# Attention of a two-layer transformer block rebuilt with heads on partitions and four 32-row groups; loads packed; expert groups of two, one and one sequences

## The chip, the cores and the metric

The kernel runs on all 8 cores of one Trainium2 chip. Each core works alone on 4 of the 32 sequences; the cores exchange nothing. The metric is the device time in microseconds of the slowest core. The engines of a core are TensorE (PE, with its weight loads PEld), VectorE (DVE), ScalarE (ACT), GpSimd (POOL) and SyncE (SP), which issues the DMAs.

## What is computed

Two layers over `x` (32 sequences of 128 positions, 128 features) with a context of the same shape. Layer 0 is cross attention (16 heads of 8, rotary position on Q and K, softmax over all 128 keys) and a mixture of 8 experts of which two count; layer 1 is cross attention in a window of 64 earlier keys and a quantised feed-forward. All is float32, except the feed-forward of layer 1, whose operands are small integers. Cut to its core:

```python
x = x + _L0_xattn_ref(_layernorm(x), ctx, ctx, Wq, Wk, Wv, Wo)      # rope, 16 heads, softmax
x = x + _L0_ffn_ref(_layernorm(x), Wg, bg, W1, b1, W2, b2)          # sum of comb[n, e] * (relu(x@W1+b1)@W2+b2)
x = x + _L1_xattn_ref(_layernorm(x), ctx, ctx, q_w, q_b, ...)       # keys q-64 .. q only
x = x + _L1_ffn_ref(_layernorm(x), W1, b1, W2, b2)                  # ternary weights, 8 bit activations, gelu
```

## The kernel before

Positions are on the 128 partitions, features along the free dimension. A unit `u` is one sequence of one layer, u = 4 * layer + sequence, eight units on a core. Every engine has its order written out by hand at the end of its block; each step waits on semaphores that the step before it raises. There is no loop: the order on PE interleaves the units with the experts.

A unit goes like this. `normalise` (L977) makes `xn`, PE turns it (L540), ACT copies it. `project_kv` (L558) makes K and V, `project_q` (L567) Q. DVE rotates Q and K in three operations (`rotate`, L1002 to L1005, and `rotated`, L1014). To keep float32 accuracy in bf16 products, each head's 8 numbers are split into high, middle and low bf16 parts, laid side by side in a slot of 64 (`high_parts` and `middle_again` on ACT, L837 and L845; `rest`, `middle_parts`, `low_parts` on DVE, L1025, L1031, L1036). PE turns the slots, two heads a transpose (`turn_qk`, L584), and ACT copies them to `QKT` (L851). `scores` (L600) computes queries by keys for a quarter of the heads (4) on 64 contract rows; DVE takes the row maxima (`maxima`, L1045), splits them in two bf16 parts, PE turns these (L610). `scores_turned` then computes keys by queries (L624) and adds, head by head, minus the maximum of each query through the selection matrix `pick` (L626), which in layer 1 also brings the mask. ACT takes the exponential (`exps`, L865). `weighted` (L639) multiplies with V, whose column of ones gives the denominators, four heads at a time on four groups of 32 columns. `turn_o` (L648), `divide` (L1072), `turn_on` (L653), `project_out` (L660) and `residual` (L1081) end the unit.

The experts run for the groups `GROUPS` of sequences (0), (1, 2) and (3): `moe_hidden` (L705), `moe_relu` (L898), `moe_out` (L723), `moe_add` (L1134), eight experts each. The bias b2 is brought by a transpose of the gates (L719) and a product (L721). The feed-forward of layer 1 is `ffn_*`. POOL takes the power -0.5 for every norm (`norm_eps` L443, `inverse_std` L451), sets constants (L439), makes the ternary weights (L483 to L492), and adds biases (`output_bias` L499, `biased` L506). `keep_warm` (L532) puts products on ones, whose result nobody reads, into PE's order: nine at the start and 26 later. PSUM is eight fixed banks with a fixed use.

Of the kernel before, what the change touches and what calls it, by code (L numbers as in the profile page):

```python
# [5 lines left out]
F32 = mybir.dt.float32  # L6
# [10 lines left out]
B = B_ALL // NCORES  # L17
# [5 lines left out]

GROUPS = ((0, 1), (1, 2), (3, 1))
NG, G = len(GROUPS), max(n for _, n in GROUPS)
GROUP_OF = [g for g, (_, n) in enumerate(GROUPS) for _ in range(n)]


GATES_TURN = 2
ADDS = E + 2  # L30
# [8 lines left out]

SLOT = 64
ROWS = 6 * DH
SPARE = SLOT - ROWS
SLOT_KEYS = S - SPARE
Q_HIGH, K_HIGH = slice(2, 5), slice(0, 3)
BOTH_HIGH, BOTH_MID = 2, 5
Q_MID, K_MID = 1, 3
Q_LOW, K_LOW = 0, 4


UNITS = 2 * B


TURNS = [
    ("qk", 0, 0), ("qk", 0, 1), ("qk", 1, 0), ("max", 0, 0), ("qk", 1, 1), ("max", 0, 1), ("qk", 2, 0),
    ("max", 1, 0), ("qk", 2, 1), ("max", 1, 1), ("max", 2, 0), ("qk", 3, 0), ("max", 2, 1), ("qk", 3, 1),
    ("max", 3, 0), ("max", 3, 1), ("qk", 4, 0), ("qk", 4, 1), ("max", 4, 0), ("max", 4, 1), ("qk", 5, 0),
    ("qk", 5, 1), ("max", 5, 0), ("qk", 6, 0), ("max", 5, 1), ("qk", 6, 1), ("max", 6, 0), ("max", 6, 1),
    ("qk", 7, 0), ("qk", 7, 1), ("max", 7, 0), ("max", 7, 1),  # L60
]

MAX_ASIDE = (0,1,6,7)
QUARTERS = 4
SCORE_BANKS = 2


SCORES = [
    ("max", 0, 0), ("max", 0, 1), ("max", 0, 2), ("max", 0, 3), ("turned", 0, 0), ("turned", 0, 1),
    ("max", 1, 0), ("max", 1, 1), ("turned", 0, 2), ("turned", 0, 3), ("max", 1, 2), ("max", 1, 3),  # L70
    ("max", 2, 0), ("max", 2, 1), ("turned", 1, 0), ("turned", 1, 1), ("max", 2, 2), ("turned", 1, 2),
    ("turned", 1, 3), ("max", 2, 3), ("turned", 2, 0), ("turned", 2, 1), ("max", 3, 0), ("max", 3, 1),
    ("turned", 2, 2), ("turned", 2, 3), ("max", 3, 2), ("max", 3, 3), ("turned", 3, 0), ("turned", 3, 1),
    ("turned", 3, 2), ("turned", 3, 3), ("max", 4, 0), ("max", 4, 1), ("max", 4, 2), ("max", 4, 3),
# [3 lines left out]
    ("turned", 6, 2), ("turned", 6, 3), ("max", 7, 0), ("max", 7, 1), ("max", 7, 2), ("max", 7, 3),  # L78
    ("turned", 7, 0), ("turned", 7, 1), ("turned", 7, 2), ("turned", 7, 3),
]  # L80
BIAS_ROWS = 3


def build(nc, t, out):
# [1258 lines left out]
```

## Time and profile before

| | |
|---|---|
| median of 3 runs | 191.56 us (188.76 to 192.54) |
| span of the profiled execution, slowest core | 189.5 us |
| spans of the 8 cores | 171.1 to 189.5 us |
| mean granted TensorE clock of the cores | 0.756 to 0.880 |
| busy: PE, DVE, ACT, POOL | 178.1, 92.3, 88.3, 32.1 us |
| instructions | 3564 |

The profiled execution is one run of the program; busy time is the time in which an engine executed an instruction. A granted clock of 1.0 is 2.4 GHz and 0.5 is 1.2 GHz; a mean between them is a stretch in which both occurred. PE's matmuls are pipelined, so the start of the next is a better measure of what one takes than its own duration.

### The profile page before, as it was taken

What the parts mean: (1) busy time and instruction counts of PE and PEld (TensorE: products, weight loads), DVE (VectorE), ACT (ScalarE), POOL (GpSimd) and SP (SyncE); (2) the same over time, 40 slices, a digit from 0 to 9 for tenths busy, and PEclk for the clock granted to TensorE, in tenths of its full rate; (3) what the DMA queues carried; (4) which work ended last, traced back from release to release, by engine and by line L of the source; (5) the groups of instructions that cost most, each with busy time, mean ns of one, the idle gap of its engine ahead of it and who ended that gap; (6) DMA issues with size and microseconds to landing.
All of it is one profiled execution on the core that took longest, in us unless ns stands there. A gap on an engine that the chain in (4) does not pass through costs nothing.

```text
span 189.5 us, 3564 instructions; the slowest of 8 cores (171.1 to 189.5 us)
## 1 busy us (share of the span) xinstructions
PE 178.1 (94%) x1235; PEld 112.3 (59%) x1235; DVE 92.3 (49%) x335; ACT 88.3 (47%) x197; POOL 32.1 (17%) x74
## 2 busy tenths in 40 slices
PE   7479999999999999999999999999999999999663
PEld 2236656555465787688776777865545655545231
DVE  1377853530244065267466445694435114706982
ACT  3056655443433446357453446674323542148462
POOL 8171300009600041010000040004000002002200
PEclk9975965555555599999999969998555555855999
DMA  4899800000000000000000000000000000000000
GB/s 80 203 260 318 280 12 0 0 3 2 0 3 0 0 0 3 0 0 5 0 0 0 3 3 0 0 5 0 0 3 0 0 3 0 0 0 5 2 28 28
DMA packets 4666, 5.93 MB, mean 31 GB/s; under 512 B 1437, under 2 KB 3752, under 8 KB 4392
## 3 DMA queue, kind: packets, MB, share of 16 engines
q1 hardware_dynamic: 4648, 5.70, 10.8%
q8 instruction: 10, 0.16, 0.3%
q14 instruction: 8, 0.07, 0.2%
HBM read 5.44 MB, written 0.26 MB: 30 GB/s over the span
## 4 chain that ended last, share of the span: by engine, by line
PE 86%; DVE 4%; DMA 3%; ACT 2%; issue 1%; POOL 1%; SPq 1%; POOLq 0%; DVEq 0%
PE S_ps L626 13%; PE S_ps L624 13%; PE H_ps L705 9%; PE Y_ps L723 9%; PE O_ps L639 7%; PE S_ps L600 7%; PE T_ps L584 6%; PE S_ps L596 3%; PE P_ps L558 3%; PE O_ps L648 3%; DMA X<-in_x 3%; PE O_ps L660 2%; PE P_ps L567 2%; SPq L386 1%; PE O_ps L653 1%
## 5 line engine op out<-in xcount | busy, mean ns | idle before, releaser
L626 PE MATMUL S_ps<-mT,pick_max 128*128 128x128 bf16 x128 | 33.7, 263 | 0.0
L624 PE MATMUL S_ps<-QKT 64*128 64x128 bf16 x128 | 33.2, 260 | 0.0
L865 ACT ACTIVATE PT<-S_ps 128x512 f32<-128x512 f32 x32 | 19.1, 596 | 28.2 <-PE S_ps L626 28.2
L1045 DVE TENSOR_REDUCE nmax<-S_ps 128x4 f32<-128x512 f32 x32 | 21.6, 690 | 20.6 <-PE S_ps L600 20.1
L898 ACT ACTIVATE hid<-H_ps,b 128x128 f32<-128x128 f32 (+1 forms) x48 | 18.1, 402 | 17.7 <-PE H_ps L705 17.0
L705 PE MATMUL H_ps<-xgT,w 128*128 128x128 f32 (+1 forms) x96 | 21.8, 344 | 0.0
L443 POOL TENSOR_SCALAR var_eps<-moments 128x1 f32<-128x1 f32 x16 | 3.8, 240 | 105.8 <-DVE moments L972 105.5
L624 PEld LDWEIGHTS S_ps<-QKT 64*128 64x128 bf16 x128 | 12.5, 98 | 14.8 <-issue 3.5
L723 PE MATMUL Y_ps<-w,hid 128*128 128x128 f32 x128 | 20.3, 291 | 0.0
L626 PEld LDWEIGHTS S_ps<-mT,pick_max 128*128 128x128 bf16 x128 | 12.9, 101 | 12.1
L1134 DVE SCALAR_TENSOR_TENSOR X<-Y_ps,comb,X 128x128 f32<-128x128 f32 x32 | 10.5, 348 | 19.5 <-PE Y_ps L723 19.3
L851 ACT COPY QKT<-T_ps 128x1024 bf16<-128x1024 bf16 x16 | 16.2, 1010 | 5.9 <-PE T_ps L584 5.8
L723 PEld LDWEIGHTS Y_ps<-w,hid 128*128 128x128 f32 x128 | 17.5, 201 | 1.6 <-issue 0.7
L705 PEld LDWEIGHTS H_ps<-xgT,w 128*128 128x128 f32 x96 | 16.1, 214 | 1.6 <-issue 1.0
L639 PE MATMUL O_ps<-PT,V 128*32 128x128 f32 x256 | 15.1, 388 | 0.0
L600 PE MATMUL S_ps<-QKT 64*128 64x128 bf16 x128 | 14.7, 265 | 0.0
L584 PE MATMUL T_ps<-identb,stack 128*128 128x128 bf16 x128 | 13.8, 272 | 0.0
L600 PEld LDWEIGHTS S_ps<-QKT 64*128 64x128 bf16 x128 | 8.3, 112 | 8.7 <-issue 7.8
L584 PEld LDWEIGHTS T_ps<-identb,stack 128*128 128x128 bf16 x128 | 11.2, 126 | 2.4 <-issue 1.3
L639 PEld LDWEIGHTS O_ps<-PT,V 128*32 128x32 f32 x256 | 9.3, 150 | 2.7 <-issue 1.9
L558 PE MATMUL P_ps<-wqkv,ctxT 128*128 128x256 f32 x16 | 7.4, 550 | 3.0 <-ACT V L828 2.8
L451 POOL TENSOR_TENSOR rstd<-var_eps,minus_half 128x1 f32<-128x1 f32 x16 | 9.1, 569 | 1.0
(135 smaller groups left out, 229.0 us busy)
## 6 DMA issues: line engine op xcount, KB each, us to landing
w<-in_w SPq DMA_DIRECT2D x2, 1024.0 KB, 8.2
pick_max<-in_c_pick SPq DMA_DIRECT2D x2, 512.0 KB, 8.4
fw<-in_fw SPq DMA_DIRECT2D x2, 256.0 KB, 5.9
wqkv<-in_wqkv SPq DMA_DIRECT2D x2, 192.0 KB, 6.3
X<-in_x SPq DMA_DIRECT2D x4, 64.0 KB, 4.7
fb<-in_fb SPq DMA_DIRECT2D x1, 256.0 KB, 9.0
out_x<-yout SPq DMA_DIRECT2D x4, 64.0 KB, 1.6
ctxT<-in_ctxT SPq DMA_DIRECT2D x1, 192.0 KB, 5.3
```

Source lines behind the costliest of these rows:

```text
L558: pe.matmul(P_ps[:, 256:512], ctxT[:, s, :], wqkv[L][:, D:3 * D], start=(L == 0), stop=True, skip_group_check=True)
L584: mm = pe.transpose(T_bf[:, (which * (H // 4) + i) * 128:(which * (H // 4) + i + 1) * 128], stack[L][u % 2][:, h:h + 2, :].rearrange("p a ...
L600: mm = pe.matmul(bank[:, i, :], operands[r:r + SLOT, 0, i, :], operands[r:r + SLOT, 1, i, :], start=(L == 0), stop=True, skip_group_check= ...
L624: pe.matmul(bank[:, i, :], operands[r:r + SLOT, 1, i, :], operands[r:r + SLOT, 0, i, :], start=True, stop=False, skip_group_check=True)
L626: mm = pe.matmul(bank[:, i, :], pick[L][:, 2 * j + b, :], mT[:, u % 2, half, :], start=False, stop=True, skip_group_check=True)
L639: mm = pe.matmul(O_ps[32 * c:32 * c + 32, 128 * j:128 * j + 128], V[u % 4][:, h, :], PT[u % 2][2 * half + h % 2][:, (h % 8) // 2, :], star ...
L705: pe.matmul((H_ps, H2_ps)[c][:, 0:n * 128], w1[:, e, c * 128:(c + 1) * 128], xgT[g][:, 0:n, :], start=True, stop=True).then_inc(m_h_ps, 1)
L723: mm = pe.matmul(y, hid[e % 2][:, c, b, :], w2[:, e, c, :], start=(c == 0), stop=(c == NCH - 1), skip_group_check=True)
L851: act.copy(QKT[u % 2][half][:, :, :, :], T_bf.rearrange("p (a j q) -> p a j q", a=2, j=H // 4)).then_inc(qkT_sb, 1)
L865: act.activation(PT[u % 2][q][:, :, :], score_bank("turned", u, q)[:, :, :], ACT.Exp).then_inc(exp_ready, 1)
L898: act.activation(hid[e % 2][:, c, 0:n, :], (H_ps, H2_ps)[c][:, 0:n * 128].rearrange("p (b q) -> p b q", b=n), ACT.Relu, bias=b1[:, e, c:c ...
L1045: dve.tensor_reduce(nmax[u % 2][:, 8 * half:8 * half + 8].rearrange("p (i b) -> p b i", b=2)[:, b, :], score_bank("max", u, q)[:, :, :], A ...
```

## The change

Features, and so heads, are on partitions: Q and K are projected already turned, and head h lies in rows 8h to 8h+7. Four heads share a group of 32 partitions, and there are four groups. For rotation, Q and K are projected twice, the second time with the columns of each pair's partner (and, in layer 1, its bias); DVE multiplies both with cosine and sine in one operation and adds them in a second. POOL spreads Q and K over four copies, in each of which only one head of each group is not zero (`mask_keys`, `mask_queries`). One float32 product on a group of 32 rows with 512 columns then gives the scores of its four heads; four of them, into four banks, give all 16. K and the masked keys of a layer are made once, independent of x. The maximum of a query comes as before through a selection matrix, now a product of 32 rows for each head; masks of layer 1 come as products of the bf16 identity with the mask, in both orders of scores. The split operands, their transposes and copies are gone.

```diff
-                for i in range(4):
-                    mm = pe.matmul(bank[:, i, :], operands[r:r + SLOT, 0, i, :], operands[r:r + SLOT, 1, i, :],
+                for r in range(ROWS):
+                    mm = pe.matmul(into[r], Q[u][row_group(r), :], K4[u][row_group(r), :, :], start=(L == 0), stop=True,
...
-                    pe.matmul(bank[:, i, :], operands[r:r + SLOT, 1, i, :], operands[r:r + SLOT, 0, i, :],
-                              start=True, stop=False, skip_group_check=True)
-                    mm = pe.matmul(bank[:, i, :], pick[L][:, 2 * j + b, :], mT[:, u % 2, half, :],
-                                   start=False, stop=True, skip_group_check=True)
+                if L == 1:
+                    for r in range(ROWS):
+                        pe.matmul(into[r], identb, maskb[:, 1, :].unsqueeze(1).broadcast_to([128, 4, 128]),
+                                  start=True, stop=False, skip_group_check=True)
+                for r in range(ROWS):
+                    pe.matmul(into[r], K[L][row_group(r), s, :], Q4[u % 4][row_group(r), :, :], start=(L == 0),
+                              stop=False, skip_group_check=True)
+                if unseen(pe, mT_sb, u + 1):
+                    pe.wait_ge(mT_sb, u + 1)
...
+                for j in range(PER_ROW):
+                    for r in range(ROWS):
+                        mm = pe.matmul(into[r][:, j * 128:(j + 1) * 128], pick[row_group(r), j, :],
+                                       mT[u % 2][row_group(r), :], start=False, stop=True, skip_group_check=True)
```

Masks on POOL, the maxima and exponentials of eight heads at a time (1024 columns over two banks) on DVE and ACT:

```diff
+                pool.tensor_tensor(K4[u][:, :, :], K[L][:, s, :].unsqueeze(1).broadcast_to([128, PER_ROW, 128]),
+                                   hmask.unsqueeze(2).broadcast_to([128, PER_ROW, 128]), ALU.mult
+                                   ).then_inc(k4_ready, 1)
...
+                dve.tensor_reduce(nmax[:, u, 8 * p:8 * p + 8], bank("max", u, p).rearrange("p (h k) -> p h k", h=8),
+                                  AX.X, ALU.max, negate=True).then_inc(max_ready, 1)
...
+                act.activation(P[u % 4][:, 8 * p:8 * p + 8, :],
+                               bank("turned", u, p).rearrange("p (h q) -> p h q", h=8), ACT.Exp
```

The experts' groups become (0, 1), (2) and (3), with four buffers of hidden values instead of two; b2 enters each expert's output bank as a product of three bf16 bias parts with ones, before the gate's weight is applied. The choice of the gates moves from DVE to POOL, except for two operations. PSUM is one tensor, and a written list (`BANKS`) says which use takes which of the eight banks next; a use waits for the last one of its bank.

```diff
-GROUPS = ((0, 1), (1, 2), (3, 1))
+GROUPS = ((0, 2), (2, 1), (3, 1))
+HID_BUFFERS = 4
...
+                pe.matmul(bank("y", g, e)[:, 0:n * 128], ones3[:, 0:128],
+                          bias3[:, ROW_B2 + e, :].unsqueeze(1).broadcast_to([3, n, D]), start=True, stop=False,
```

Loads are packed: ten tensors of 128 rows in place of some thirty, in the order in which they are used. A wait on a value that the engine has already waited for is left out. Of the `keep_warm` products only the nine at the start stay. The order on each engine is written anew:

```diff
+    "a": (("x0", D), ("ident", 128)),
+    "b": (("ctx0", S), ("wk0", 2 * D), ("ropek0", 2 * 128)),
...
+            keep_warm(9, "xn", 0); turn_xn(0); project_k(0); project_q(0); project_k(1); scores(0); project_v(0)
...
+            project_k(3); turn_on(0); turn_max(2); weighted(1, 0); weighted(1, 1); project_out(0)
...
+            constants(9); constants(10); spread_pick(); mask_keys(0); norm_eps(0, 1); inverse_std(0, 1)
+            bias_part(0); bias_part(1); mask_keys(1); mask_queries(0); bias_part(2); norm_eps(0, 2)
+            inverse_std(0, 2); mask_queries(1); bias_part(3); bias_part(4); mask_keys(2); norm_eps(0, 3)
+            mask_queries(2); mask_keys(3); inverse_std(0, 3); mask_keys(4); norm_eps(1, 0); inverse_std(1, 0)
```

## Rows read from the trace of the kernel before

**Rows 1.** The page, parts 1, 2 and 4; slices of 4.7 us

```profile
PE 178.1 (94%) x1235; PEld 112.3 (59%) x1235; DVE 92.3 (49%) x335; ACT 88.3 (47%) x197; POOL 32.1 (17%) x74
...
PEclk9975965555555599999999969998555555855999
...
PE 86%; DVE 4%; DMA 3%; ACT 2%; issue 1%; POOL 1%; SPq 1%; POOLq 0%; DVEq 0%
```

**Rows 2.** Busy time, clock and DMA by stage A to D, core 0

```profile
core 0: us, PE busy (x) PEld busy (x) DVE busy (x) ACT busy (x) POOL busy (x), PEclk, DMA share, GB/s
0.00:60.60 60.60, 55.96 (x349) 31.56 (x350) 27.83 (x96) 26.38 (x54) 18.55 (x43) 0.65 0.33 91
60.60:128.30 67.70, 67.70 (x541) 52.17 (x542) 36.42 (x139) 35.90 (x93) 7.47 (x16) 0.93 0.01 1
128.30:177.30 49.00, 48.31 (x308) 26.14 (x307) 20.34 (x77) 20.20 (x40) 4.81 (x12) 0.58 0.00 1
177.30:189.50 12.20, 6.10 (x43) 2.44 (x41) 7.66 (x28) 5.86 (x10) 1.30 (x3) 0.99 0.07 22
```

**Rows 3.** The same view, stage C of core 2

```profile
121.30:158.90 37.60, 36.32 (x306) 21.43 (x306) 20.15 (x76) 20.20 (x40) 4.80 (x12) 0.86 0.01 2
```

**Rows 4.** Costliest groups of PE: line, tiles, shapes, count | busy us, mean ns

```profile
L626 PE MATMUL S_ps<-mT,pick_max 128*128 128x128 bf16 x128 | 33.7, 263 | 0.0
```

**Rows 5.** Chain in order of time (start us, us, what), L624 at each clock

```profile
42.53 0.22 PE S_ps L624
...
75.19 0.16 PE S_ps L624
```

**Rows 6.** Same chain, merged pieces: scores, transposes, weighted, experts, bias

```profile
23.72 0.45 PE T_ps L584 x8
24.17 0.33 PE S_ps L600 x4
...
32.11 0.55 PE S_ps L600 x8
...
34.49 0.54 PE S_ps L600 x4
...
41.52 1.01 PE O_ps L639 x16
46.05 0.85 PE T_ps L584 x8
...
114.48 0.16 PE P_ps L565
...
115.05 0.45 PE H_ps L705 x4
...
116.22 0.57 PE O_ps L639 x16
```

**Rows 7.** Groups of DVE and ACT: maxima, rotation, exponentials, QKT copies

```profile
L1045 DVE TENSOR_REDUCE nmax<-S_ps 128x4 f32<-128x512 f32 x32 | 21.6, 690 | 20.6 <-PE S_ps L600 20.1
...
L1002 DVE TENSOR_TENSOR rot<-P_ps,rope 128x256 f32<-128x256 f32 x8 | 3.3, 418 | 6.1 <-PE P_ps L567 6.1
...
L865 ACT ACTIVATE PT<-S_ps 128x512 f32<-128x512 f32 x32 | 19.1, 596 | 28.2 <-PE S_ps L626 28.2
L851 ACT COPY QKT<-T_ps 128x1024 bf16<-128x1024 bf16 x16 | 16.2, 1010 | 5.9 <-PE T_ps L584 5.8
```

**Rows 8.** Groups of POOL, and one DVE instruction of the timeline

```profile
L487 POOL TENSOR_SCALAR wclip<-wtmp 128x512 f32<-128x512 f32 x2 | 3.9, 1940 | 0.2
L443 POOL TENSOR_SCALAR var_eps<-moments 128x1 f32<-128x1 f32 x16 | 3.8, 240 | 105.8 <-DVE moments L972 105.5
L439 POOL MEMSET V<- 128x512 f32 x4 | 1.9, 525 | 0.0
...
L506 POOL TENSOR_TENSOR xb<-X,fb 128x128 f32<-128x128 f32 x4 | 1.8, 454 | 26.1 <-DVE X L1081 26.1
...
4.45 0.81 DVE L977 TENSOR_SCALAR xn<-X,moments,rstd 128x128 f32<-128x128 f32 x1 [1.27 <-POOL rstd L451]
```

More of the change, by code:

```diff
@@ L84, in build @@
+PACK_OF = {name: p for p, parts in PACKS.items() for name, _ in parts}
 def build(nc, t, out):
@@ new lines, in expert, with added, banks_of, bank @@
+        def expert(g, e):
+            return g * E + e
+        def added(g, e):
+            first, n = GROUPS[g]
+            return first * E + (e + 1) * n
+        def banks_of(use, first):
+            return range(first, first + 2) if use[0] in WIDE else (first,)
+        def bank(*use):
+            b = next(first for other, first in BANKS if other == use)
+            return PS[:, b * 512:(b + len(banks_of(use, b))) * 512]
+        def freed(use):
+            kind, i = use[0], use[1:]
+            if kind in ("xn", "q", "max", "turned", "mt", "o"):
+                u = i[0]
+                pair = u * PAIRS + (i[1] if len(i) > 1 else 0) + 1
+                return {"xn": (xnT_sb, u + 1), "q": (q_turning, u + 1), "max": (max_ready, pair),
+                        "turned": (exp_ready, pair), "mt": (mT_sb, u + 1), "o": (x_done, u + 1)}[kind]
+            if kind == "hid":
+                return m_h_sb, (expert(*i) + 1) * NCH
+            if kind == "y":
+                return m_y_added, added(*i)
+            return {"k": k_turning, "v": v_sb, "gate": m_logit_sb, "ws": wstep, "fx": f_xqT_sb, "fh": f_hpre,
+                    "ft": f_hqT_sb, "fy": f_out}[kind], i[0] + 1
@@ L380, in build, with held_before @@
+        def held_before(use):
+            at = next(n for n, (other, _) in enumerate(BANKS) if other == use)
+            for b in banks_of(*BANKS[at]):
+                before = [other for other, first in BANKS[:at] if b in banks_of(other, first)]
+                if before:
+                    yield freed(before[-1])
         block = ctx.enter_context(nc.Block())
@@ new lines, in moe_top @@
+                if unseen(dve, m_logit_ps, g + 1):
+                    dve.wait_ge(m_logit_ps, g + 1)
+                dve.tensor_copy(logit[:, at, :],
+                                bank("gate", g)[:, 256:256 + n * E].rearrange("p (b e) -> p b e", b=n)
+                                ).then_inc(m_logit_sb, 1)
+                if unseen(dve, m_logit_sb, g + 1):
+                    dve.wait_ge(m_logit_sb, g + 1)
+                dve.memset(carry[:, 0:1], 0.0)
+                for s in range(first, first + n):
+                    dve.max(top[:, s, :], logit[:, s, :]).then_inc(m_top, 1)
@@ L1328, with pack @@
     }
-    arrays.update(constants())
+    def pack(p, own):
+        x, c = a["x"][own], a["ctx_1024"][own].transpose(0, 2, 1)
+        rows = {**words, **{f"x{s}": [x[s]] for s in range(B)}, **{f"ctx{s}": [c[s]] for s in range(B)}}
+        return np.concatenate([part.reshape(128, -1) for name, _ in PACKS[p] for part in rows[name]], 1)
+    own_packs = [p for p, parts in PACKS.items() if any(name[:-1] in ("x", "ctx") for name, _ in parts)]
+    arrays.update({f"pack_{p}": pack(p, slice(0, B)) for p in PACKS if p not in own_packs})
     arrays = {k: np.ascontiguousarray(v) for k, v in arrays.items()}
```

1578 lines of the change are left out of this document (786 added, 792 removed), and 11 rows, old and new, of the table BANKS.

## The prediction

> **What bounds the kernel now.** I read the page first: TensorE (PE) is busy for 94% of the span and carries 86% of the chain that ended last; VectorE and ScalarE are busy for less than half [rows 1]. So the question is what TensorE does and at which clock. The clock line shows two levels, full (2.4 GHz) and half (1.2 GHz): half from about 28 to 66 us (a slice is 4.7 us) and again from 128 to 160, full where the experts run between [rows 1]. I cut the span at three instructions of the chain: A, start to the first hidden product of the experts; B, to the last expert add; C, to the residual add of the last attention; D, the rest of the feed-forward. Core 0 spends 60.6, 67.7, 49.0 and 12.2 us in them, at granted clocks 0.65, 0.93, 0.58 and 0.99 [rows 2]. Core 2 of the same run needs 37.6 us for stage C at 0.86 [rows 3]. PE is saturated in A to C, and A and C are what the clock stretches: they hold the attention.
>
> In the attention the costliest line is L626, 128 instructions, 33.7 us [rows 4]; L624 has as many of the same length. They alternate 64 contract rows (keys by queries) with 128 (the row maximum through `pick`). Started one behind the other they take 0.22 us each at half clock and 0.16 us at full clock [rows 5]; the same kind of product without alternation (eight transposes in 0.85 or 0.45 us) takes 0.11 or 0.056 us [rows 6]. So half or more of the pair's time is not streaming, and the clock stays at half during it.
>
> **The change, part by part.** Times are given as high/low clock, per unit (one sequence of one layer; eight units).
>
> Removed on PE: sixteen pairs, 16 x 0.32 = 5.1 / 16 x 0.44 = 7.0 us [rows 5]; four quarter scores of four products, 0.33/0.54 each, 1.3/2.2 [rows 6]; sixteen transposes of the split operands, 0.9/1.7 [rows 6]. Sum 7.3/10.9.
>
> Added on PE: twice (scores, turned scores) four float32 products of 512 columns on four 32-row groups. The trace has no 32-row group. Nearest: `weighted`, float32 too, eight heads of 128 columns on four column groups, takes 0.57/1.01 [rows 6]. One head's product alone is 0.225 at full clock (four expert instructions, two products, in 0.45) [rows 6], so eight in a row would be 1.8: column groups overlap. Row groups do too: eight bf16 score products on two 64-row groups take 0.55, as long as four on one, 0.54, both at half clock [rows 6]. A set of 512 columns is twice the columns per group: 2 x 0.57 = 1.1 / 2.0. The bounds: 0.5 if a set cost no more than one `weighted` half, and four in a row, 4 x 4 x 0.225 = 3.6 (half clock 6.9). I take 1.1/2.0, since that row has the same type and four groups. The Trainium skill (TensorE: Matmul & The Clock Gate, "Measured speedup vs the span model") gives 3.07x for four row tiles of 512 columns; by it, as an estimate, a set is 3.6 / 3.07 = 1.2 and the kernel 1 to 2 us longer. The maximum then needs sixteen products of 128 bf16 columns on the same groups, 0.3/0.5 [rows 6]. The partner columns of Q and K (rotation by a second projection) add two products, 0.45/0.9. Sum 1.1 + 1.1 + 0.3 + 0.45 = 3.0 / 5.4, so a unit saves 4.3/5.5 and eight save 34/44. Layer 1 adds four mask products of 512 bf16 columns in the turned scores, about 0.22/0.43 each: 3.5/7 over four units. The experts' bias becomes 24 small products at 0.16 [rows 6], 3.8; the gate transposes that they replace cost about 3. PE net: -30 at full, -36 at half clock. The 512-column sets leave no alternation inside, so I expect the clock to be full in most of A and C.
>
> VectorE: rotation, parts and maxima. Of about seven operations of 128 to 256 columns per unit (0.42 at 256 [rows 7]) two multiplies and two adds stay, 1.4: about -1.4 per unit. Maxima: two of 1024 columns instead of four of 512 (0.69 each [rows 7]); 1.38 at most, 1.2 with the fixed part once, 2.4 instead of 2.8. ScalarE loses the QKT copies, 16 x 1.01 [rows 7], and the operand copies; exponentials go from 0.60 for 512 columns to between 0.6 and 1.2, I take 1.02, for 1024 [rows 7]. Neither engine bounds; both lie on each unit's chain.
>
> GpSimd (POOL) gains sixteen masks of 512 elements with two inputs. The trace has two inputs at 128 elements, 0.454, and one at 1, 0.24 [rows 8]; the slope gives 0.24 + 4 x 0.214 = 1.1. Bounds: 0.53, a memset of 512, and 1.94, the dearest form at 512 [rows 8]. I take 1.1, as the two-input row is nearest. They stand in POOL's queue before the scores: behind a waiting mask stand the norm's `norm_eps` and `inverse_std`, and for those DVE waits. They also hold up DVE: the normalise of 128 columns at 4.45 us ran 0.81 beside memsets [rows 8], twice what 256 columns take [rows 7]; half a microsecond for some of sixteen masks, hidden unless it is on the chain. The gate's picks move from DVE to POOL, about 2 us a group, hidden behind hidden products unless the adds wait.
>
> Loads: stage A moves 91 GB/s x 60.6 us = 5.5 MB [rows 2]; the packed tensors sum to 4.9 MB in 13 issues, so they end earlier. The first x comes with the identity, +0.5 us, in the walk below. Otherwise zero; 2 us if layer 1's pack is late. The warm fillers (26 after the first nine) lie in waits: zero, or a lower clock in the tail, +1.5.
>
> **The sum.** A: x normalised at 5. Then POOL is in order until the query mask of sequence 2: remaining memsets 2.4 (0.53 each [rows 8]), six masks 6.6, pick 0.5, two norms at 0.8, five bias steps 1.9, so 18. Sequence 1 has its maxima by then, and at 21, when they are split and turned, come turned scores 1.4, two exponentials 2.0 behind those of sequence 0, weighted 1.1, copy 0.6, turns 0.6, divide 0.6, output 0.5, behind projections of layer 1 (4): residual of sequence 1 at about 31. The first expert group now needs sequences 0 and 1: norm 1.7, turn and copy 0.6, scores and rotations put before them 3.2: 36.5; 1.5 for half clock: 38, against 60.6. B: experts are 32 x 4 products x 0.225 = 28.8, bias 3.8, gates 1.4, units 3 to 6 as placed in the written order (3.5 + 2 x 5.2 + 1) 15, waits 1: 50, against 67.7. C: chain of the last unit from its expert add: norm 1.6, projection 1.3, rotation 0.7, masked scores 2, maxima 2.4, split and turn 1.2, picks 0.3, exponentials 2.0, weighted to residual 4.2, twenty hand-overs of 0.06: 17; in its way on DVE and ScalarE unit 6's maxima, divides and feed-forward starts and the Gelu table 1.3: 8; half clock 2: 27, against 49. D: sequences 2 and 3 now end as a pair: 12.2 plus 1.8: 14. Sum 38 + 50 + 27 + 14 = 129, against the profiled 189.5; the median of the runs is 2 us above that execution, so **131 us**.
>
> **Rivals.** (1) Staircase, 0.12. A float32 product is two instructions; if the second of group r must start before the first of group r+1, a set is five passes of 0.45, 2.3 instead of 1.1: 16 x 1.2 = 19, 150 us. Against it: the eight heads of `weighted` in 0.57 are no staircase (nine passes of 0.11 would be 1.0) [rows 6]. The Trainium skill (TensorE: Matmul & The Clock Gate, "The mechanism") says matmuls start and end strictly in program order, which would make this happen; by that rule, 150. (2) Clock stays at half in A and C as now, 0.10: 189.5 - 36 + 2 = 155. For: core 0 has it through 40 us now [rows 2]; against: the pair alternation is gone. (3) Four in a row at full clock, 0.06: 16 x 2.5 = 40, 171 us; against, the 0.55 for eight. (4) The other side, 0.04: four in a row at half clock, 6.9 instead of 1.1 to 2.0, on PE's path in every unit: 80 us more, about 210. It decides once a set costs 3.8 us more than I take, (191 - 131) / 16. (5) Masks at 1.94: +6 in A, +2 in C, 139; inside the main case.
>
> **How the numbers follow.** Main case 0.66, with 116 to 146 of its own: A 33 to 44, B 47 to 54, C 22 to 32, D 13 to 16. The range takes in staircase and half clock: 114 to 158. Outside are (3), (4) and a remainder of 0.02, with the tails of the main case. A measurement of this kernel tells about 2% from no change. Faster is the main case, (1), (2), (3): 0.94; within 2%: the remainder, 0.02; slower: (4), 0.04.
>
> **What would show it.** The four row groups in one set starting within 0.1 us and a set of 1.1 us (right), 2.3 (staircase) or 3.6 (in a row); granted clock near 1 in A and C; masks of 1.1 us on POOL; first hidden product at 38, last expert add at 88, last residual at 115. The forecast is wrong if POOL's queue holds scores back beyond sequence 2, if PE idles over 3 us in B, or if the fewer, larger hand-overs make each unit's chain the bound: then C shows DVE and ScalarE in the chain that ended last, not PE.

## The result and the profile after

The kernel now takes 136.03 us, the median of 6 runs (135.75 to 137.0), against 190.41 us for the kernel before in 6 runs on the same chip. The ratio is 0.716, with a 95% interval of 0.709 to 0.722. The forecast was 131 us, 114 to 158. In some executions of every kernel the cores of one die show a lower granted clock and the time is longer; where one stands out, the times below leave it out. The profiled execution has spans of 130.6 to 134.0 us over the cores; the page is that of the slowest, core 5.

The page, parts 1, 2 and 4, which answer to [rows 1] (a slice is 3.35 us):

```profile
PE 115.2 (86%) x1028; PEld 77.1 (58%) x1028; DVE 77.6 (58%) x245; ACT 54.9 (41%) x124; POOL 51.4 (38%) x104
...
PEclk9999999999999999999999999999999999965555
...
PE 71%; DVE 15%; POOL 5%; ACT 4%; issue 4%; DVEq 0%; POOLq 0%; ACTq 0%
```

The busy time by stage, cut at the same instructions as in [rows 2]: first hidden product, last expert add, last attention residual. The columns are those of [rows 2]. One cut differs: the second stretch ends here where the last expert add starts, and in [rows 2] where it ends, 0.35 us later. Cut as in [rows 2], B is 54.1 us and C 22.6, and these two are used below.

```profile
core 5: us, PE busy (x) PEld busy (x) DVE busy (x) ACT busy (x) POOL busy (x), PEclk, DMA share, GB/s
0.00:42.20 42.20, 35.29 (x316) 22.75 (x317) 27.43 (x60) 12.70 (x24) 24.23 (x50) 1.00 0.41 119
42.20:96.00 53.80, 53.80 (x429) 40.16 (x431) 24.99 (x97) 24.36 (x67) 19.56 (x39) 1.00 0.01 2
96.00:118.90 22.90, 20.30 (x253) 10.89 (x249) 15.54 (x49) 10.84 (x22) 5.70 (x11) 0.99 0.01 1
118.90:134.00 15.10, 5.82 (x36) 3.31 (x36) 9.66 (x43) 6.96 (x12) 1.91 (x5) 0.50 0.06 17
```

TensorE lost 63 us of busy time and is now at the full clock until the last attention ends. Stage A fell from 60.6 to 42.2 us, B from 67.7 to 54.1, C from 49.0 to 22.6; D rose from 12.2 to 15.1. B is 54.1 on every core, and what lies behind stage A takes 91.8 to 92.0 us on all eight, so the cores differ in stage A alone. Only D, where TensorE is busy 5.8 of 15.1 us, is at half clock.

The chain in order of time (start us, us, what) has the new products. Its first three pieces here are early in stage A.

```profile
10.25 2.09 PE PS L668 x8
12.34 2.01 PE PS L640 x8
14.56 1.71 PE PS L602 x8
...
39.22 1.07 PE PS L668 x8
...
50.47 0.21 PE PS L808
50.68 1.09 PE PS L813 x8
...
60.63 0.22 PE PS L705 x16
...
62.19 0.64 PE PS L813 x4
...
71.58 0.45 PE PS L795 x4
...
74.19 0.86 PE PS L665 x4
75.05 1.07 PE PS L668 x8
```

A set of four scores on four row groups (L668, and L697 for the turned scores; x8 since a float32 product is two instructions) takes 1.07 us. Inside it the first instructions of the four products start within 0.02 us (9.64 to 9.66 us on core 0), and their second instructions together 0.53 us later. The products of 10 to 16 us took about twice their usual time on core 5: 2.09 for a set, 1.71 for eight of L602, which take 0.89 on core 0. The granted clock of that stretch is 1.00 in the record of core 5 all the same; on core 4, where the set took as long, the record shows 0.50 from 10 to 13 us, and on core 1 0.57 from 7 to 9 and 0.72 from 9 to 12. Core 0, at full rate from the start, reached the first hidden product at 38.8 us, core 5 at 42.2.

The groups of POOL and VectorE that answer to [rows 7] and [rows 8], and their timeline at 4.5 us (start us, us, engine line):

```profile
L1090 DVE TENSOR_REDUCE nmax<-PS 128x8 f32<-128x1024 f32 x16 | 19.0, 1218 | 3.3 <-PE PS L668 3.3
L921 ACT ACTIVATE P<-PS 128x1024 f32<-128x1024 f32 x16 | 15.5, 1024 | 11.2 <-PE PS L705 11.2
...
L441 POOL TENSOR_TENSOR Kmasked<-K,pack_c 128x512 f32<-128x512 f32 x8 | 8.2, 1036 | 8.5 <-DVE K L1069 8.5
```

```profile
4.42 0.30 POOL L411 MEMSET ones<- 3x256 bf16 x1
4.51 2.18 DVE L1039 TENSOR_SCALAR xn<-pack_a,moments,rstd 128x128 f32<-128x128 f32 x1 [1.00 <-POOL rstd L431]
4.67 0.09 POOL L411 MEMSET absmax<- 128x8 f32 x1
4.71 1.90 POOL L411 MEMSET V<- 128x512 f32 x4
```

Two maxima of eight heads cost 2.4 us a unit, a mask 1.04. The first normalise began while POOL was in its memsets and ended with them, after 2.18 us. The same instruction had taken 0.81 us at this place before [rows 8]. All eight cores show it (2.18 to 2.74 us). The third normalise, behind a query mask, takes 0.98 us on all of them.

### The profile page after: what moved, and what is told of

Its sections match the earlier page's. It is cut to its first block, busy times and chain, and to the rows that moved or that the text cites. A ratio compares the mean times of both kernels' runs of the same rounds, so it can differ in the third digit from the quotient of the medians.

```text
span 134.0 us, 2744 instructions; the slowest of 8 cores (130.6 to 134.0 us)
## 1 busy us (share of the span) xinstructions
PE 115.2 (86%) x1028; PEld 77.1 (58%) x1028; DVE 77.6 (58%) x245; ACT 54.9 (41%) x124; POOL 51.4 (38%) x104
## 4 chain that ended last, share of the span: by engine, by line
PE 71%; DVE 15%; POOL 5%; ACT 4%; issue 4%; DVEq 0%; POOLq 0%; ACTq 0%
PE PS L813 14%; PE PS L795 11%; PE PS L668 6%; PE PS L697 5%; PE PS L723 4%; PE PS L602 4%; PE PS L623 3%; PE PS L808 3%; PE PS L665 3%; PE PS L694 3%; DVE nmax L1090 3%; DVE xn L1039 2%; PE PS L749 2%; POOL rstd L431 2%; PE PS L732 2%
## 5 line engine op out<-in xcount | busy, mean ns | idle before, releaser
L961 ACT ACTIVATE hid<-PS,pack_f 128x128 f32<-128x128 f32 (+1 forms) x48 | 16.5, 407 | 14.5 <-PE PS L795 7.2
L1090 DVE TENSOR_REDUCE nmax<-PS 128x8 f32<-128x1024 f32 x16 | 19.0, 1218 | 3.3 <-PE PS L668 3.3
L813 PE MATMUL PS<-pack_h,hid 128*128 128x128 f32 x128 | 20.7, 294 | 0.0
L921 ACT ACTIVATE P<-PS 128x1024 f32<-128x1024 f32 x16 | 15.5, 1024 | 11.2 <-PE PS L705 11.2
L813 PEld LDWEIGHTS PS<-pack_h,hid 128*128 128x128 f32 x128 | 16.1, 190 | 2.1 <-issue 0.2
L795 PE MATMUL PS<-xgT,pack_g 128*128 128x128 f32 (+1 forms) x96 | 16.5, 315 | 0.0
L795 PEld LDWEIGHTS PS<-xgT,pack_g 128*128 128x128 f32 x96 | 13.9, 191 | 1.1 <-DVE pack_e L1174 0.2
L668 PE MATMUL PS<-Kmasked,Q 32*128 32x512 f32 x64 | 10.1, 701 | 1.7 <-DVE Q L1084 1.2
L697 PE MATMUL PS<-Qmasked,K 32*128 32x512 f32 x64 | 9.1, 639 | 1.0 <-DVE nmax L1090 1.0
L723 PE MATMUL PS<-P,V 128*32 128x128 f32 x256 | 9.3, 277 | 0.2 <-ACT P L921 0.2
```

The lines of the kernel that those rows point to most:

```text
L668: mm = pe.matmul(into[r], Q[u][row_group(r), :], K4[u][row_group(r), :, :], start=(L == 0), stop=True, skip_group_check=True)
L697: pe.matmul(into[r], K[L][row_group(r), s, :], Q4[u % 4][row_group(r), :, :], start=(L == 0), stop=False, skip_group_check=True)
L723: mm = pe.matmul(bank("o", u)[32 * i:32 * i + 32, 128 * r:128 * r + 128], V[L][:, s, h, :], P[u % 4][:, h, :], start=True, stop=True, skip ...
L795: mm = pe.matmul(bank("hid", g, e)[:, c * n * 128:(c + 1) * n * 128], w1[:, e, c * 128:(c + 1) * 128], xgT[g][:, :, :], start=True, stop=T ...
L813: mm = pe.matmul(bank("y", g, e)[:, b * 128:(b + 1) * 128], hid[expert(g, e) % HID_BUFFERS][:, c, b, :], w2[:, e, c, :], start=False, stop ...
L921: act.activation(P[u % 4][:, 8 * p:8 * p + 8, :], bank("turned", u, p).rearrange("p (h q) -> p h q", h=8), ACT.Exp).then_inc(exp_ready, 1)
```

## The experiments

Each run had the kernel before beside it on the same chip. It took 191.48 us (184.66 to 192.44, 7 runs) beside the kernels with two changes in a bank, on one row group, with moved memsets and with seventeen fillers; 193.31 us (7 runs) beside those with four and six changes, without b2 and with fillers in the tail; 190.28 us (11 runs) beside the padded bias and the best kernel; 190.75 us (7 runs) beside the two row groups and the doubled masks. Between chips a per cent is not told apart, so where a gain is small the stage windows decide: behind stage A the cores of one kernel agree within 0.2 us.

**1. How much does the alternation alone cost?** Three edits of the kernel before, which change only the order of the four pairs in a bank (and, with it, which product starts the bank; that is the same in all three, so between them only the order differs). The first, shown here, puts all four 64-row products ahead of the four 128-row ones; the second alternates by two, the third shifts the 128-row products by one place.

```diff
                 for i in range(4):
+                    pe.matmul(bank[:, i, :], operands[r:r + SLOT, 1, i, :], operands[r:r + SLOT, 0, i, :],
+                              start=(i == 0), stop=False, skip_group_check=True)
+                for i in range(4):
                     j = 4 * half + i
-                    pe.matmul(bank[:, i, :], operands[r:r + SLOT, 1, i, :], operands[r:r + SLOT, 0, i, :],
-                              start=True, stop=False, skip_group_check=True)
                     mm = pe.matmul(bank[:, i, :], pick[L][:, 2 * j + b, :], mT[:, u % 2, half, :],
                                    start=False, stop=True, skip_group_check=True)
```

> The kernel before, with one edit: of the four pairs of a bank (64-row product of keys by queries, 128-row product of the maximum) the four 64-row products now come first and the four 128-row products behind them, so that TensorE changes the number of contract rows twice per bank and not eight times. Nothing else changes. Theory of the prediction (half or more of a pair is the change between 64 and 128 rows): a pair costs 0.32 us and without alternation 2 x 0.056 = 0.11 and a share of two changes, 0.05; 128 pairs x 0.15 = 19 us less at full clock, up to 128 x 0.2 = 26 at half: 165 to 172 us against 190. If the alternation is also what kept the clock at half, the granted clock rises in A and C and the time falls to 150 to 160. Rival (the 0.16 us of each product is its own length, because a product waits for its weights or for its accumulation in the same bank): within 4 us of the kernel before.

> The kernel before, with the four pairs of a bank as two 64-row products, two 128-row, two 64-row, two 128-row: four changes of the number of contract rows per bank instead of eight (two in the kernel of 146 us). Theory (the cost is per change): four pairs took 4 x 0.32 = 1.28 us at full clock with eight changes and 2 x 0.33 = 0.66 with two, so 0.104 per change; with four 0.86 a bank, 32 x 0.42 = 13 us less in direct time, and the clock somewhere between: 155 to 175. Rival (each second product waits because it accumulates on the columns that the product just ahead of it wrote): distance two is enough, a bank takes 0.66 to 0.7 and the kernel 146 to 150.

> The kernel before, with the order 64, 64, 128, 64, 128, 64, 128, 128 rows in a bank: no product accumulates on the columns of the one just ahead of it, but the number of contract rows still changes six times per bank. Theory (cost per change, 0.104 us): a bank 1.07 us, 32 x 0.21 = 7 us less in direct time; the clock falls to half in A and C as before or somewhat less: 170 to 185. Rival (accumulation on the columns just written): a bank 0.66 to 0.7, the kernel 146 to 150.

Measured; first the span and clock of the fastest core of the kernels with two, four and six changes in a bank, one fence each:

```profile
core 2: 137.4 us, clock 1.000
```

```profile
core 2: 144.7 us, clock 0.988
```

```profile
core 4: 152.0 us, clock 0.989
```

| changes of contract rows per bank | median us (runs) | fastest core, its clock |
|---|---|---|
| 8 (before) | 191.48, 193.31 | 171.1, 0.880 |
| 6 | 171.23 (170.45 to 171.38) | 152.0, 0.989 |
| 4 | 154.16 (153.96 to 154.37) | 144.7, 0.988 |
| 2 | 146.09 (145.39 to 147.61) | 137.4, 1.000 |

The kernel with two changes gained more than was expected of it: 146 us, where the lowest range, for a risen clock, was 150 to 160. With six changes and fewer the fastest cores are at full clock (0.988 to 1.000) and show the direct cost: 7.3 us for each two changes, over 32 banks 0.114 us per change. The chain shows the same inside a bank (kernel with six changes, core 4; then kernel with two changes, core 0):

```profile
30.88 0.16 PE S_ps L628
31.05 0.16 PE S_ps L624
31.20 0.22 PE S_ps L628 x2
31.42 0.21 PE S_ps L624 x2
```

```profile
20.24 0.33 PE S_ps L627 x4
```

From start to start, 0.15 to 0.16 us pass between two products where the number of rows changes, and 0.056 to 0.066 where it does not: two up to a change in 0.22, four in 0.33. In the trace it is the product ahead of the change that is long. The rival, a wait because the second product adds to the columns of the one just ahead of it, is refuted: the kernel with six changes has no such neighbours and still pays 0.16. At 0.105 us per change, eight changes cost 32 x 6 x 0.105 = 20 us more than two, but 45 us were gained. The other 25 go with the half clock, which shrinks with the changes as well: the fastest core rises from 0.880 to 1.000, and the slowest core from 0.756 to 0.953.

So an edit of a few lines of the kernel before gives 45 of the 54 us. Its stages, on core 2:

```profile
0.00:40.09 40.09, 35.24 (x369) 22.20 (x369) 27.35 (x94) 26.35 (x57) 18.30 (x43) 1.00 0.51 137
40.09:97.43 57.34, 57.34 (x524) 45.69 (x521) 36.59 (x140) 35.00 (x91) 7.49 (x16) 1.00 0.01 2
97.43:125.16 27.73, 26.01 (x306) 16.51 (x306) 20.14 (x76) 19.60 (x40) 4.83 (x12) 1.00 0.01 2
125.16:137.40 12.24, 6.14 (x43) 2.46 (x41) 7.71 (x29) 5.86 (x10) 1.30 (x3) 1.00 0.07 22
```

Beside these the changed kernel has 38.8 (core 0) to 42.2, 54.1, 22.6 and 15.1: 1.3 us less at best in A, 3.2 in B, 5.1 in C, and 2.9 more in D. That is what four row groups, larger hand-overs and the new grouping of the experts add once the alternation is out; no run parts these three.

**2. Do four row groups run at once?** All four products of a set on one group, then on two groups in turn:

```diff
-                    mm = pe.matmul(into[r], Q[u][row_group(r), :], K4[u][row_group(r), :, :], start=(L == 0), stop=True,
+                    mm = pe.matmul(into[r], Q[u][row_group(0), :], K4[u][row_group(0), :, :], start=(L == 0), stop=True,
```

The same stands in the turned scores and in the products of the maximum; in the second kernel it is `row_group(r % 2)`.

> The changed kernel, with all four score products of a set, and the sixteen products of the row maximum that belong to a turned set, taken from row group 0 (groups 1 to 3 of the operands are not read, so the scores of 12 of the 16 heads are left out and those of group 0 stand in their place). The number, size and type of the instructions stay. Theory (the gain rests on four row groups that run at once): a set goes from 1.1 us to 4 x 4 x 0.225 = 3.6 us, the sixteen small products from 0.43 to 16 x 0.056 = 0.9; sixteen sets x 2.5 and eight x 0.5 = 44 us of TensorE, nearly all on the path because TensorE is busy 86% of the span: 136 + 44 less what idle time takes up (at most a third of 19 us) = 174 to 180 us. Rival (row groups hardly overlap, the set is short for another reason, such as wide products): a set stays under 1.5 us and the time under 145 us. If the loss is over 50 us, the clock has fallen too: then the granted clock shows half in A or C.

> The changed kernel with the four score products of a set, and the sixteen of the maximum, on two row groups in turn (0, 1, 0, 1; the scores of the heads of groups 2 and 3 are left out, and those of 0 and 1 stand in their place). With one group a set took 3.62 us at full clock and 7.12 at half, with four 1.07. Theory (groups overlap fully, a group's own products stand in a row): a set is 2 x 0.9 = 1.8, 16 x 0.75 = 12 us more at full clock, 148, and more if the clock falls to half in part (up to 175). Rival (staircase: the second half of a product must start before the next product's first): the order 0, 1, 0, 1 gives a set of 2.3 us or more, 16 x 1.2 = 20 us: 156 or more at full clock.

Measured: 236.21 us (234.71 to 238.82) on one group, 165.97 us (165.52 to 166.5) on two. Chain of the kernel on one group, core 3, at half and at full rate, and of the kernel on two groups, core 3. The record of core 3 reads a clock of 1.00 at its 7.12 us; core 1 has the same 7.12 us at a recorded 0.50.

```profile
50.31 7.12 PE PS L697 x8
...
65.26 3.62 PE PS L697 x8
68.88 0.89 PE PS L705 x16
```

```profile
28.59 3.71 PE PS L697 x8
...
40.02 1.92 PE PS L697 x8
41.94 0.45 PE PS L705 x16
```

At full clock a set is 3.62 us on one group, 1.92 on two, 1.07 on four: a group's own products stand in a row at 0.9 each, and the groups overlap but for some 0.15 us. That is the main case's 1.1; the staircase would have been 2.3. The time of the kernel on two groups, 166 us, fits either account of the expectation; the length of the set decides. For one group the size of the loss was wrong: 100 us and not 44. Its page shows why (PE and PEclk of the kernel on one group, then PEclk on two):

```profile
PE 218.7 (93%) x1028; PEld 129.2 (55%) x1028; DVE 78.9 (34%) x245; ACT 55.3 (24%) x124; POOL 51.5 (22%) x104
...
PEclk9999755555555867999589755995557598557855
```

```profile
PEclk9999985555555599999999999999999999996555
```

With one group the clock is half in much of the time, although TensorE is busy for 93% of the span; with two, from about 25 to 57 us; with four, only in short stretches before D. By the expectation's own sum the lost overlap is 44 us at full clock; the other 56 us went with the half clock. This is an estimate, as no run has one group at full clock throughout. Being busy did not keep the clock up: the busy share was higher than the changed kernel's 86%.

**3. The bias products.** The products of b2 left out, and then kept but made with 128 contract rows in place of 3, as are those of the projections of layer 1. The second kernel is made from that of experiment 4 whose memsets are moved, which takes 133.79 us and has the same stage B.

```diff
-                pe.matmul(bank("y", g, e)[:, 0:n * 128], ones3[:, 0:128],
-                          bias3[:, ROW_B2 + e, :].unsqueeze(1).broadcast_to([3, n, D]), start=True, stop=False,
-                          skip_group_check=True)
...
-                                       hid[expert(g, e) % HID_BUFFERS][:, c, b, :], w2[:, e, c, :], start=False,
+                                       hid[expert(g, e) % HID_BUFFERS][:, c, b, :], w2[:, e, c, :], start=(b == 0 and c == 0),
```

```diff
-        bias3 = sb("bias3", [3, BIAS_ROWS, D], BF16)
-        ones3 = sb("ones3", [3, 2 * 128], BF16)
+        bias3 = sb("bias3", [128, BIAS_ROWS, D], BF16)
+        ones3 = sb("ones3", [128, 2 * 128], BF16)
...
+            pool.memset(bias3[:, :, :].bitcast(F32), 0.0).then_inc(bias3_zero, 1)
```

> The changed kernel without the 24 bias products of the experts' second matrix (b2 is left out of the sum; the first product of each bank starts the accumulation). Theory (in stage B and at its end each stands on TensorE's path with the 0.21 us that the chain shows, 24 x 0.21 = 5, and the products behind it overlap better without the change from 3 to 128 rows, up to 24 x 0.1 more): 128.5 to 131.5 against 136. If only the forecast's 0.16 counts: 132. Rival (the path at the experts is Gelu or the adds on VectorE): within 1.5 us of 136.

> The kernel of 133.8 us (V[1]'s memsets moved), with the bias products at 128 contract rows instead of 3: the tile of the biases has 128 rows, of which all but the first three are zero, and the ones have 128 rows. One memset on GpSimd is added, where it was idle. All products are still made. Theory (a product costs 0.1 us more at each change of the number of contract rows, both ways, as in the kernel before): of the 0.33 us that each of 24 bias products cost, 0.2 goes, and as much in the some 20 of the projections: 133.8 - 44 x 0.2 = 125 if all lie on the path, 128 if only those of the experts do. Rival (what a bias product costs is its own issue and drain, whatever its rows): 133 to 134.5.

Measured: 128.05 us (127.45 to 128.92) without b2, against 136.03; 124.3 to 125.97 us for the padded one, against 133.79 of the kernel it is made from. Stage B of both:

```profile
39.72:85.79 46.07, 46.07 (x425) 37.13 (x427) 25.06 (x97) 24.44 (x67) 19.70 (x40) 1.00 0.01 2
```

```profile
40.03:87.35 47.32, 47.32 (x445) 39.04 (x447) 25.44 (x98) 24.47 (x67) 20.40 (x40) 1.00 0.01 2
```

Without b2 stage B is 8.0 us shorter (it is 54.1 in the changed kernel), 0.33 us for each of 24 products. With all of them kept, at 128 rows, it is 6.8 us shorter, some of which is from the six padded biases of the query projections in B. The chain of the padded kernel:

```profile
48.11 0.11 PE PS L812
48.22 0.89 PE PS L817 x8
```

The bias product went from 0.21 to 0.11, and the eight behind it from 1.09 to 0.89: with its own length, a product of 3 rows between products of 128 and the eight behind it take 1.30 us, and 1.00 at 128 rows. By the starts of the products the 0.3 has three parts: the last product ahead holds TensorE 0.21 and not 0.11, the bias product 0.21 and not 0.11, the first product behind 0.21 and not 0.11. This is so for the eight experts' products of 256 columns. For the sixteen of 128 columns the bias product takes 0.155 and not 0.056 and the first behind loses 0.05, 0.25 in all. That makes 8 x 0.3 + 16 x 0.25 = 6.4 us; with the products themselves, 8 x 0.11 + 16 x 0.056 = 1.8, it is the 8.0 of stage B. The larger product, most of it on zeros, is the cheaper one; only the number of rows differs between the two kernels' bias products. The Trainium skill (TensorEngine Tiling (Array Packing), "Key Properties") says that a change of tiling mode drains TensorE; the 0.105 us per change in the banks of experiment 1 and the 0.25 to 0.3 for the two changes around a bias product agree with a cost at each change; the drain itself no run shows.

**4. The first normalise, and the half-rate products of stage A.**

```diff
-            norm_eps(0, 0); inverse_std(0, 0); constants(5); constants(6); constants(7); constants(8)
-            constants(9); constants(10); spread_pick(); mask_keys(0); norm_eps(0, 1); inverse_std(0, 1)
+            norm_eps(0, 0); inverse_std(0, 0); constants(5); constants(6)
+            spread_pick(); mask_keys(0); norm_eps(0, 1); inverse_std(0, 1)
...
-            mask_queries(2); mask_keys(3); inverse_std(0, 3); mask_keys(4); norm_eps(1, 0); inverse_std(1, 0)
+            mask_queries(2); mask_keys(3); inverse_std(0, 3)
+            constants(7); constants(8); constants(9); constants(10); mask_keys(4); norm_eps(1, 0); inverse_std(1, 0)
```

```diff
-            keep_warm(9, "xn", 0); turn_xn(0); project_k(0); project_q(0); project_k(1); scores(0); project_v(0)
+            keep_warm(17, "xn", 0); turn_xn(0); project_k(0); project_q(0); project_k(1); scores(0); project_v(0)
```

> The changed kernel, with the four memsets of V[1] on GpSimd moved from the start, where they lie beside the first normalise on VectorE (2.18 us there), to just ahead of the fifth key mask, where GpSimd was idle for 6 us. Theory (VectorE and GpSimd stretch each other, and the first normalise stands on the chain of stage A): the first normalise falls from 2.2 to about 0.4 us, the first transpose of x comes about 1.8 us earlier, and the kernel gains 1.5 to 3 us: 133 to 134.5. Rival (stage A ends by another chain: weights' arrival or TensorE's own work): the normalise is short and the first hidden product is where it was, within 0.5 us. The slope: if the normalise stays at 2 us, the memsets are not the cause.

> The changed kernel with 17 instead of 9 filler products at the start, so that TensorE doesn't idle from 5.0 to 6.8 us before the first transpose. Theory (the cores whose products ran at half rate between about 7 and 16 us fell to it because of this idle stretch): the sets of that stretch take 1.1 instead of 2.1 us on every core, the slow cores come to the span of the fastest, 130.6, and the slowest core gains 2 to 3 us: 133 to 134. Rival (the fall has another cause, such as the later waits between small products): the products there keep their lengths and the time stays within 1 us.

Measured: 133.79 us (132.86 to 134.9) and 134.06 us (133.68 to 134.25). The timeline of the first, core 0:

```profile
4.51 0.35 DVE L1040 TENSOR_SCALAR xn<-pack_a,moments,rstd 128x128 f32<-128x128 f32 x1 [1.00 <-POOL rstd L431]
...
10.31 2.54 DVE L1040 TENSOR_SCALAR xn<-pack_d,moments,rstd 128x128 f32<-128x128 f32 x1
10.34 0.42 POOL L465 TENSOR_TENSOR bias_rest<-biases,bias_parts 15x128 f32<-15x128 f32 x1
10.73 1.03 POOL L441 TENSOR_TENSOR Kmasked<-K,pack_c 128x512 f32<-128x512 f32 x1
11.72 1.03 POOL L452 TENSOR_TENSOR Qmasked<-Q,pack_c 128x512 f32<-128x512 f32 x1
```

The first normalise fell from 2.18 to 0.35 us. On seven cores stage A ends at 38.1 to 39.2 us, after 38.8 to 42.2. Of the 1.8 us that the normalise lost, only 0.7 came through: a core without half-rate stretches has its first hidden product at 38.1 us (core 3), after 38.8 (core 0 of the changed kernel). The rest of the 2.2 us between the medians is probably in how the half-rate stretches fell; no run shows it alone. Core 0, the slowest, has the next normalise caught in the same way: its record begins 0.03 us ahead of that of POOL's subtraction and ends with the second mask, after 2.54 us. On the seven other cores it began 0.24 to 0.29 us ahead of the subtraction and took 0.32 to 0.35 us. So it is no sharing at half speed. It is all or nothing. The Trainium skill (SBUF — State Buffer, "SBUF: two separate sides") says that a VectorE operation in a two-port mode and a GpSimd operation lock a common pair of ports for a whole instruction, and that the one which starts second is fully blocked. The 0.35 us, free, and the 2.18 and 2.54 us, blocked, agree, with one difference: the normalise waited here for several GpSimd instructions in a row, not for one. Which mode it ran in, no run shows.

With seventeen fillers the normalise was as slow as before, but the first set of stage A took 1.14 us on core 5 and not 2.09, and no core has a set of twice the time before 17 us; stage A ends at 38.9 to 40.1 us on all of them. So the first fall went with the idle stretch ahead of the first transpose, as the theory said. A second one, at 17 to 20 us, stayed on some cores (the set at 18.06 on core 1 took 2.09), and its cause was not tried. In the kernel with the moved memsets both falls occur, on different cores.

**5. Masks on POOL.** Each mask made twice, those of the keys as shown and those of the queries alike:

```diff
+                pool.tensor_tensor(scratch[(2 * u) % 3][:, :, :], K[L][:, s, :].unsqueeze(1).broadcast_to([128, PER_ROW, 128]),
+                                   hmask.unsqueeze(2).broadcast_to([128, PER_ROW, 128]), ALU.mult)
                 pool.tensor_tensor(K4[u][:, :, :], K[L][:, s, :].unsqueeze(1).broadcast_to([128, PER_ROW, 128]),
```

> The changed kernel with each of the sixteen masks on GpSimd made twice (the first time into a scratch tile), 16 x 1.04 = 17 us more of GpSimd. Theory (the masks are on the path in stage A, where the first scores wait for them, and nearly nowhere else): five to eight of the sixteen add their length, 5 to 9 us: 141 to 145. Rival (GpSimd's queue is hidden by TensorE's work, as the chain with 5% for GpSimd says): under 3 us. Rival (GpSimd is a hidden bound; and VectorE is stretched beside it): over 12 us.

Measured: 139.94 to 141.31 us, some 4.8 more than the changed kernel for 17 us of work. Its stages on core 4:

```profile
0.00:46.04 46.04, 36.38 (x316) 22.87 (x317) 30.69 (x60) 12.86 (x24) 33.82 (x60) 0.96 0.38 109
46.04:100.50 54.46, 54.20 (x441) 40.50 (x443) 25.65 (x97) 24.36 (x67) 24.22 (x44) 1.00 0.01 2
```

Nearly all of it is in stage A, 44.4 to 46.0 us over the cores after 38.8 to 42.2. B takes 54.5 us after 54.1: from there on the masks are hidden but for 0.3 us.

**6. Fillers in the tail.**

```diff
-            project_out(6); turn_on(7); project_out(7); ffn_turn_x(2); ffn_up(2); ffn_turn_x(3); ffn_turn_h(0)
+            project_out(6); turn_on(7); project_out(7); keep_warm(18, "fx", 2); ffn_turn_x(2); keep_warm(1, "fx", 3); ffn_up(2)
...
```

> The changed kernel with filler products in the feed-forward's waits of stage D (18 ahead of the turn of sequence 2, and 1, 1, 6, 6, 2 further on), where the granted clock is 0.50 and TensorE is busy 5.8 of 15.1 us. Theory (the half clock costs the products of D their double time: L834 0.61 instead of 0.38, L854 0.62 instead of 0.41, four such steps on the chain): D falls from 15.1 to 14, the kernel by 0.7 to 1.2 us. Rival (the fillers delay the products behind them by up to 0.2 us each, or the clock stays at half): no gain, up to 1.5 us slower.

Measured: 136.19 us (134.87 to 137.17), no gain in the whole. Stage D, core 0:

```profile
119.90:133.90 14.00, 10.48 (x69) 4.98 (x67) 9.61 (x42) 6.75 (x12) 1.92 (x5) 0.98 0.06 19
```

D did fall by 1.1 us, at full clock, and what lies behind stage A takes 90.8 to 91.0 us on all eight cores, after 91.8 to 92.0. The slowest core of this run simply reached the first hidden product at 43.2 us, later than any core of the changed kernel; nothing was changed ahead of it. The half-rate stretch in A falls out differently from run to run and hid the gain.

**7. The best of it.** The padded kernel, the waits of the masked operands behind the mask products, eleven first fillers:

```diff
+                if unseen(pe, k4_ready, u + 1):
+                    pe.wait_ge(k4_ready, u + 1)
                 for r in range(ROWS):
                     mm = pe.matmul(into[r], Q[u][row_group(r), :], K4[u][row_group(r), :, :], start=(L == 0), stop=True,
...
```

> The kernel of the run before, with the waits for the masked operands put behind the four mask products of layer 1 (so that these can run while the masks are made) and eleven instead of nine fillers at the start. Theory (in stage C the unit's chain is the path, and four mask products of 0.86 us stand in it twice per unit): two to four units gain up to 0.9 us: 1.5 to 3 us below the run before. Rival (those products delay other units' products as much as they save): within 0.7 us of it.

Measured: 122.9 to 124.58 us, 9% below the changed kernel. Stage C is 21.4 us after 21.8, so the moved waits give 0.4 and not the 1.5 to 3 that were expected of them: the mask products were not what each unit waited for. The slowest core gained about 2 us in stage A (37.7 after 40.0). The moved waits do nothing there, as its four units are of layer 0, which has no mask products; whether the two more fillers did it or the way the half-rate stretches fell, the runs don't part. The tail's fillers are not in it.

## Why the forecast was right, and where it missed

**What bounds.** Right: TensorE, and its clock in A and C. The clock rose to full in both, as the forecast expected of an order without alternation; experiment 1 shows that the alternation was what held it down. The forecast counted the pairs as 5.1 to 7.0 us a unit, removed by the rebuild. It did not ask what their order alone is worth: that is 45 us, and the rest of the change gives about 10 on top. It had the bound and the cause right, and did not see how much of the gain needs no rebuilding.

**Row groups.** Right: 1.07 us for a set at full clock and 2.0 to 2.1 at half, forecast 1.1 and 2.0. One group to four is 3.62 / 1.07 = 3.4, more than the 3.07 by which the forecast's other estimate came to 1.2. The sixteen products of the maximum add 0.22 on the chain, forecast 0.3; the four mask products of layer 1 take 0.86 to 1.04, forecast 4 x 0.22.

**The staircase** (0.12): refuted by the 1.92 for two groups and 1.07 for four. Its condition, that the second instruction of one group starts before the first of the next, does not hold either: all four first instructions start within 0.02 us and the second ones 0.53 us later, so the 150 us worked out by that order did not come. **Half clock in A and C** (0.10): did not come, except for stretches of a few microseconds in stage A. **Four in a row** (0.06 and 0.04): refuted for this kernel, and measured where it was forced: 3.62 and 7.12 us, forecast 3.6 and 6.9; at half clock it gives 236 us, beyond the 210 of the rival. **Masks at 1.94**: they took 1.04, forecast 1.1.

**Stage A**, forecast 38, measured 42.2 on the slowest core and 38.8 on the fastest. The walk had x normalised at 5; that was 6.7, as the normalise took 2.18 us beside the memsets and not its old 0.81. Experiment 4 finds 0.7 us of that on the path. The 3.4 us between the fastest and the slowest core are the half-rate stretches of TensorE, for which the forecast had 1.5. Of the 1.6 us that are left, 0.8 are the walk's own addition, whose terms up to the residual of sequence 1 give 31.8 and not 31; the other 0.8 no run assigns. POOL's queue counts in this stage alone: the doubled masks lengthened it by 3.8 us on the slowest core and 5.6 on the fastest. The forecast's half a microsecond for a normalise beside a mask was 0.98 - 0.35 = 0.6 where it waited for one mask, and 2.2 where it waited for two and a subtraction.

**Stage B**, forecast 50, measured 54.1. The step that failed is "24 small products at 0.16 [rows 6], 3.8": they cost 8.0. The row it came from holds the time from the start of such a product to that of the next, and so one of its two changes, and it is of 128 columns. The other change lengthens the product ahead of it (24 x 0.1), the first product behind loses 0.05 to 0.1 (1.6), and eight of them have 256 columns (0.4): 4.4 on top of 3.8, within 0.2 of what was measured. The forecast priced exactly this cost in what was removed, the change between 64 and 128 rows, and didn't look for it in what was added.

**Stage C**, forecast 27, measured 22.6: full clock throughout, so the 2 us for half clock were not due. For the other 2.4 the other unit's work that was put in the way probably fitted into waits; that is read off the sum and was not tested. **Stage D**, forecast 14, measured 15.1: the half clock without fillers, which the forecast priced at "zero, or a lower clock in the tail, +1.5" and left out of the sum. Experiment 6 gives back 1.1.

The sum of the misses is 4.2 + 4.1 - 4.4 + 1.1 = 5.0 us: 134.0 after 129 forecast for the profiled execution. Without the miss of C, which goes the other way, it would be 9.4; that the whole came this close is in part luck.

## What to carry to other kernels

Before a stage of small matmuls is rebuilt, look at its order on TensorE: where products of different numbers of contract rows alternate, group them or pad them to the same number, since each change cost 0.1 us and many of them brought the clock down for everything around. Price what a change adds by the same rules as what it removes, a small bias product by the way in and the way out. A normalise on VectorE that starts behind a run of GpSimd instructions, or at the same moment, can wait for all of them; place it ahead, or put GpSimd's fill work where VectorE has none.

## What the runs showed of the hardware

A product of 128 rows of mostly zeros was faster than one of 3 rows between others of 128 (with the eight products behind it 1.00 and 1.30 us). The clock fell on a TensorE that was 93% busy, with products of 32 rows on one group, and stayed up with the same products on four groups, but for stretches of a few microseconds in stage A. Products took up to twice their time between 7 and 16 us on core 5 while the granted clock in its record was 1.00, and so did the sets on one group at 50 us on core 3 of that kernel; so early in a trace the duration of a known product tells the clock better than the record. Four float32 products on four row groups start together, and so do their second instructions. A normalise on VectorE of 0.35 us took 2.54 us when it and a GpSimd subtraction began within 0.03 us, and 0.32 to 0.35 when it began 0.24 us or more ahead.
